# Graph network in four layers: the place of the segment sums in the merged message stage, and of its first index loads

### Which function is being tuned?

```python
h = relu(layernorm(x))                  # x already holds the attention layer's result
msg_input = concat([h[src], h[dst], edge_feats])
messages = relu(msg_input @ W_msg1 + b_msg1) @ W_msg2 + b_msg2
agg = segment_sum(messages, dst, num_segments=n)
```

### What does the change do?

TensorE's `sum_equal(g - 2, e)` moves from behind `end_sums(g, k, s)` to in front of it. ScalarE's `sums_out(g - 2, e)`, the eviction of those sums, moves from behind the activation that makes `u` to in front of the first wait for group g's gathers. The index loads of groups 0 and 1 are issued by SyncE ahead of the node loads of group 0, and ahead of group 0's `he` and `xe`, instead of in their own steps.

```diff
@@ SyncE
-                index_loads(sp, K, g, k, e, idx_d, row_d)
+                if past(g, 2):
+                    index_loads(sp, K, g, k, e, idx_d, row_d)
...
+            for g in (0, 1):
+                index_loads(sp, K, g, 0, g, idx_d, row_d)
             node_loads(0, 0)
             sweep(sp, groups, step, NS)
@@ ScalarE
+                if past(g, 2):
+                    sums_out(g - 2, e)
                 act.wait_ge(src_in[e], 16 * T * (half(k, s) + 1))
...
                 last.then_inc(u_ready, 1)
-                if past(g, 2):
-                    sums_out(g - 2, e)
                 node_rows(g, s, 0)
@@ TensorE
                 if past(g, 1):
                     node_sum(g - 1, (s - 1) % NS, 0)
+                if past(g, 2):
+                    sum_equal(g - 2, e)
                 end_sums(g, k, s)
-                if past(g, 2):
-                    sum_equal(g - 2, e)
                 if past(g, 1):
                     node_sum(g - 1, (s - 1) % NS, 1)
```

More of the change, by code:

```diff
@@ L890, in step @@
                     node_sum(g - 1, (s - 1) % NS, 0)
-                end_sums(g, k, s)
                 if past(g, 2):
                     sum_equal(g - 2, e)
+                end_sums(g, k, s)
                 if past(g, 1):
```

### What does the profiler show before the change?

One profiled execution on the slowest core, in us unless ns is written; L12 is line 12 of the kernel. 1 busy time (PEld: TensorE's weight loads), 2 busy tenths in 40 slices (PEclk: granted clock), 3 DMA queues, 4 the chain that ended last, 5 costly groups with the idle time before them and its releaser, 6 DMA issues. The chain is left out here.

```text
span 5046.3 us, 66536 instructions
## 1 busy us (share of the span) xinstructions
PE 3249.6 (64%) x14308; PEld 2183.9 (43%) x14308; DVE 2638.2 (52%) x9367; ACT 2593.1 (51%) x6523; POOL 2863.1 (57%) x2454
## 2 busy tenths in 40 slices
PE   0222222177777777799996888888699999722222
PEld 0111111144444444455553655555477777522222
DVE  2444444267776667588885333333288888611111
ACT  3555555354444444588885433333399999500000
POOL 3777777556666666222223777777511111377777
PEclk8555555588888888899998898998899999855555
DMA  8555555556666666465653333333334444333333
GB/s 308 146 146 146 145 146 145 128 166 175 176 176 176 176 166 163 122 207 201 206 201 131 67 66 66 66 66 66 72 126 142 143 143 141 106 60 59 61 59 47
DMA packets 417100, 669.77 MB, mean 133 GB/s; under 512 B 91554, under 2 KB 195175, under 8 KB 415324
## 3 DMA queue, kind: packets, MB, share of 16 engines
q1 hardware_dynamic: 237286, 441.38, 26.5%
q0 software_dynamic: 172480, 193.43, 20.8%
q10 hardware_dynamic: 7222, 33.88, 1.7%
HBM read 358.61 MB, written 309.81 MB: 132 GB/s over the span
## 5 line engine op out<-in xcount | busy, mean ns | idle before, releaser
L264 POOL DMA_INDIRECT agg<-msg_out,msg_target x392 | 628.3, 1603 | 327.8 <-issue 213.1
L240 PE MATMUL att_sums<-att_val,att_same 128*128 128x130 f32 x784 | 184.4, 428 | 762.7 <-ACT att_val L451 402.8
L240 PEld LDWEIGHTS att_sums<-att_val,att_same 128*128 128x128 f32 x784 | 171.8, 331 | 775.0 <-issue 775.0
L284 POOL DMA_INDIRECT att_x_ends<-in_x,att_idx x392 | 389.2, 993 | 179.5 <-issue 108.8
L240 PE MATMUL conv_sums<-conv_x_dst,conv_same 128*128 128x128 f32 x784 | 180.5, 423 | 460.7 <-DVE conv_same L211 222.8
L284 POOL DMA_INDIRECT msg_a_ends<-agg,msg_idx x392 | 384.5, 981 | 150.8 <-issue 117.9
L1210 POOL TENSOR_TENSOR gru_inv<-gru_var,power 128x4 f32<-128x4 f32 x98 | 146.8, 1498 | 506.7 <-DVE gru_var L1247 506.7
L1441 POOL DMA_DIRECT2D out_rows<-ff_res x98 | 53.0, 541 | 631.9 <-ACT ff_xw L1605 630.2
L240 PEld LDWEIGHTS conv_sums<-conv_x_dst,conv_same 128*128 128x128 f32 x784 | 168.1, 326 | 473.1 <-issue 244.5
L264 POOL DMA_INDIRECT out_rows<-conv_out,conv_target x196 | 315.6, 1610 | 89.4 <-issue 64.9
L264 POOL DMA_INDIRECT agg<-att_out,att_target x196 | 316.1, 1613 | 86.2 <-issue 55.5
(11 more groups left out here) (193 smaller groups left out, 10001.7 us busy)
## 6 DMA issues: line engine op xcount, KB each, us to landing
msg_nagg<-agg SPq DMA_DIRECT2D x98, 260.0 KB, 7.7
x<-msg_nx SPq DMA_DIRECT2D x98, 260.0 KB, 7.1
gru_x<-x SPq DMA_DIRECT2D x98, 260.0 KB, 2.8
agg<-zero SPq DMA_DIRECT2D x49, 512.0 KB
ends_x<-att_x_ends SPq DMA_DIRECT2D x49, 512.0 KB
ends_h<-att_h SPq DMA_DIRECT2D x49, 512.0 KB
msg_nx<-in_x SPq DMA_DIRECT2D x98, 256.0 KB, 6.8
msg_row<-in_dst_row SPq DMA_DIRECT2D x98, 256.0 KB, 4.2
```

Of the source, the lines that this page charges most:

```text
L240: product = nc.tensor.matmul(sums[:, j, 0:columns], K.same[:, s, i, (j - first) * P:(j - first + 1) * P], rows[:, s, i, :], start=(i == fi ...
L264: pool.indirect_dma_start(table[:, :], bass.IndirectOffsetOnAxis(ap=K.target[:, s, j:j + 1], axis=0), out[:, s, j, :], None, compute_op=AL ...
L284: pool.indirect_dma_start(rows[:, s, j, :], None, source[:, :], bass.IndirectOffsetOnAxis(ap=K.idx[:, s, at + j:at + j + 1], axis=0)).then ...
```

### How long did it take before?

| | us |
|---|---|
| median of 3 runs | 5067.45 |
| lowest, highest | 5059.17, 5071.45 |
| profiled execution | 5047.9 |
| its span | 5046.3 |
| PE busy | 3249.6 (64%) |
| DVE busy | 2638.2 (52%) |
| ACT busy | 2593.1 (51%) |
| POOL busy | 2863.1 (57%) |

### What was expected?

The prediction took a loop over two groups, through gathers, VectorE's step and index loads, to bound the first message stage. From a three-run median of 5067 us: 5067 - 19 - 5 - 2 + 12 = 5053 us, range 5032 to 5077 us.

### Did it help?

New time over old: 1.0036, so close to no change.

| | before | after |
|---|---|---|
| median, us (7 runs each) | 5058.43 | 5079.69 |
| lowest, highest | 5051.67, 5071.45 | 5072.97, 5081.86 |
| profiled execution: its span | 5046.3 | 5080.2 |
| PE busy | 3249.6 | 3233.9 |
| DVE busy | 2638.2 | 2640.7 |

The ratio is 1.0036, with a 95% interval of 1.0023 to 1.0049: 21 us slower. No engine was given more work, and no busy time moved by more than 0.5%; the stage lasts longer. VectorE's first instruction for each group, `msg_den`, marks the groups. Its row of before, and then of after: line, engine, instruction, count, shortest/median/longest in ns, first and last start in us.

A forecast was written before the change was run, and what follows sets the result against it.

The forecast's parts named there:

- a loop over two groups: First message stage: gathers, VectorE's step, index loads for group g+2; a microsecond off VectorE's step saves about half per group.
- The sums fill idle time, minus 19 us.: TensorE before the end sums: the older group's sums, 1.95 us, go into idle time; most of 33.2 us goes, saving 19 us.
- The 33.2 us: VectorE's waits for TensorE's end sums in 42 groups, 21.1 and 12.1 us; most was expected to go.
- Half of the 24 us, since a delayed group falls back until it has idle time in front.: In 21 groups with gathers already landed, the sums delay the end sums by 1.95 us: 24 us in all, 12 expected.
- case for a slower kernel: Early and late groups keep alternating, late ones pay 1.95 us, TensorE gains nothing: about 5089 us; slower by over 0.3%: 0.14.
- TensorE comes out warm.: TensorE at the end sums: after the older group's sums it runs warm; condition for most of the 33.2 us going.
- let nothing else change: Rest of the kernel: nothing beyond the listed effects changes; no time was set against it.
- ScalarE's eviction and the first index loads: Eviction off ScalarE's path between u and the transposed copies: 5 us saved; first indices no longer behind four node loads: 2 us.

### Why was the prediction wrong?

The main cause: in TensorE's new order the sums of the older group lie in a round that runs from one group's end sums to the next, and in that round every microsecond counts in full. With TensorE's move alone the kernel took 5079.3 us against 5050.9 (1.0058); with everything but that move it took 5046.3 (0.9991). With the sums done twice in the new place it took 5169.1 us, 89 us more than the changed kernel, 1.9 us for each of 47 groups. The loss also needs TensorE's low clock: with products of zeros that kept TensorE busy, the same new order took 5031.1 us (0.9961). The kernel before ran at the low clock as well (0.86 of full speed in this stage, 0.85 after the change), but there the round was short enough not to bind.

**The bound.** The prediction read the stage as a loop over two groups: gathers land, VectorE works, indices for the group after next are loaded, gathers start. The traces bear this out for the kernel before. Raising the granted clock there from 0.86 to 0.98, by products that filled TensorE's idle time, gave a ratio of 1.0019, and VectorE went on losing about 90 us to gathers in 900 us. No run changed the gathers or the index loads themselves. What the prediction left out is a second round, close behind the first: end sums, division, moments, `u`, transposes, hidden products, node sum, next end sums. In the kernel before this round takes 19.5 to 20.0 us where nothing holds it up, as in ten of 41 groups, and 20.4 us in three more with slow hidden products; the average group, most of them held up by gathers, took 21.24 us. The sums add 1.78 us. In the changed kernel the round took 21.42 us on average in 24 of 40 groups, and 22.50 us in the 16 in which the hidden products ran at the lower clock as well. The move made the shorter of the two rounds the longer one. Only what it rose above the old bound came out as loss: 21.86 instead of 21.24 us for a group, 30 us over the stage. In the changed kernel with TensorE kept busy, the same round takes 20.47 us at its shortest, and the gathers bind again: VectorE waited 83.2 us for them, and a group took 20.99 us. Why the loop over the gathers takes 20.99 us there and 21.24 us in the kernel before was not taken apart.

**"The sums fill idle time, minus 19 us."** This step missed. The idle time in front of the end sums was there because the gathers came late in 21 of 42 groups. Once the round was longer than the gathers need, they came late no more (VectorE's wait for them fell from 92.5 to 6.7 us), and there was no idle time to fill. VectorE's wait for the end sums rose from 33.2 to 86.2 us instead of vanishing. The 33.2 us were also read too high as a price of slow products. The first pair of end sums took about 2 us in only 9 of 41 groups of the kernel before, and VectorE's wait for the first end's sums was 12.1 us, in 9 groups. The other 21.1 us, about 0.5 us in each group, are its wait for the second end's sums, and that wait stayed (23.7 us) when all end sums ran fast.

**"Half of the 24 us, since a delayed group falls back until it has idle time in front."** The prediction charged the 1.95 us of the sums to half of the groups, at half price, and then halved it again. This is the step that turned the sign. The delay did remove the waits for gathers, but a group that falls back takes its successor with it: TensorE's next end sums wait for this group's transposes and hidden products, so the distance stays the same and no idle time appears. The round grew by the sums in all groups, not in 21 of 42, and in full, not by half. The prediction's case for a slower kernel, in which 24 us are lost to these sums, named 5089 us and came nearer to the measured 5080, by luck: it assumed that half of the groups pay and said nothing of the round, and its own terms, 5067 - 5 - 2 + 24, give 5084.

**"TensorE comes out warm."** The end sums did: with the sums ahead of them their products take 1.02 us for a pair where they had taken up to 2.07. But the prediction let nothing else change, and the idle time moved to the front of the transposes, which had 4.3 us of it and now have 6.1. They run at the lower clock in every group, 1.97 us for eight, as they did in 24 of 41 groups of the kernel before; the average there was 1.76. That the clock matters in the new round is shown: with six added products in that idle time the granted clock went from 0.85 to 1.00, the eight transposes took 1.09 us, and the kernel ran in 5031 us, 49 us below the changed one. The Trainium skill, "TensorE: Matmul & The Clock Gate", Part 1 ("The HAM clock gate"), says that the throttled clock is the default and that activity releases it; the trace agrees, with 0.85 against 1.00. With TensorE kept busy the new order does gain: it takes 0.9961 of the time of before, where the same kernel with TensorE's old order, filled with four products, takes 1.0042, and the kernel before, filled likewise, 1.0019. With the idle time left as it was, the longer round cost more than that.

**ScalarE's eviction and the first index loads.** Forecast at 5 and 2 us. With TensorE's old order they measured 5 us together (0.9991, 0.9981 to 1.0000, so 0 to 10 us), which fits. In the changed kernel nothing of it shows: 5079.7 us, against 5079.3 with TensorE's move alone in another set. The eviction takes 0.58 us, and ScalarE, freed of it behind `u`, now waits 0.52 us in each group for the slow transposes.

### What carries over to other kernels?

Before you move work into an engine's idle time, ask what keeps that idle time open: if it is a wait for something that runs ahead once the engine is slower, it closes as soon as it is used. Write down every closed round of waits and program orders, with its length, and not only the longest; work moved from outside a round to inside it costs its whole time as soon as that round is the longest. Where idle time is long enough to lower the clock, look at which products follow it and whether they are on the round that binds: filling the idle time with products was worth 49 us in the new order and nothing in the kernel before.

### What did the runs show of the hardware?

The length of an idle stretch did not alone decide the clock at which TensorE came out of it. In the kernel before, the transposes at 1511.58 us followed 4.28 us of idle time and ran at the higher clock, the next ones at 1536.21 us followed 4.27 us and fell to the lower one after two transposes:

```profile
1511.58 0.33 PE L901 MATMUL msg_p_src<-ident,msg_u 128*128 128x128 f32 x1 [4.28 <-ACT msg_u L820]
...
1511.74 0.27 PE L902 MATMUL msg_p_dst<-ident,msg_u 128*128 128x128 f32 x1
...
1536.21 0.33 PE L901 MATMUL msg_p_src<-ident,msg_u 128*128 128x128 f32 x1 [4.27 <-ACT msg_u L820]
1536.37 0.35 PE L902 MATMUL msg_p_dst<-ident,msg_u 128*128 128x128 f32 x1
1536.52 0.42 PE L901 MATMUL msg_p_src<-ident,msg_u 128*128 128x128 f32 x1
```

After 6.05 us and more they were slow in all of the changed kernel's 49 groups (the shortest `msg_p_src` transpose took 417 ns there, against 272 before). And products of the identity and zeros raise the granted clock: six of them in each group took it from 0.85 to 1.00.
